# Two transformer layers on one core: the half of the channels taken one token late, by copies between partitions instead of products with shift matrices

## The edit

The late half is no longer made on TensorE. It gets a place in SBUF, in the upper channels of `O`, and SyncE issues three copies for each stream as soon as the last `wo` bank has been added to `Y`: 127 partitions one down, the last partition of three blocks to the first partition of the next, and a row of zeros for the first token. VectorE waits for the three together and reads SBUF where it read PSUM, and normalizes in place. TensorE's turning of the normalized tile waits for VectorE's signal. The load of the next `Y` moves behind both streams' copies in SyncE's list.

```diff
-        shift, carry = R.sb("shift", [P]), R.sb("carry", [P])
+        nothing = R.sb("nothing", [P])
...
+        LATER = [x[:, :, P:D] for x in O]
...
@@ SyncE, in the loop over pairs
                         for s in two:
 
-                            hold(sp, K.sp_passed, *ring.moved(t, ("late", s)))
+                            hold(sp, K.sp_passed, *stored[s].at(t, 0))
+                            sp.wait_ge(*ring.moved(t, ("wo", s, NT // 2 - 1)))
+                            sp.dma_start(LATER[s][1:P], Y[s][0:P - 1, :, P:D]).then_inc(late_in[s].sem, 16)
+                            sp.dma_start(LATER[s][0:1, 1:NT], Y[s][P - 1:P, 0:NT - 1, P:D]).then_inc(late_in[s].sem, 16)
+                            sp.dma_start(LATER[s][0:1, 0], nothing[0:1, :]).then_inc(late_in[s].sem, 16)
+                        for s in two:
+
+                            hold(sp, K.sp_passed, *normed.at(t, s + 1))
                             sp.wait_ge(*yb2.at(t, s + 1))
                             hold(sp, K.sp_passed, *stored[s].at(t, 0))
                             sp.dma_start(Y[s][:], yb[(t + 1) * STREAMS + s]).then_inc(y_in[s].sem, 16)
...
@@ VectorE
-                            v.wait_ge(*ring.ready(t, ("late", s)))
+                            v.wait_ge(*late_in[s].at(t, 48))
...
-                                nc.vector.bn_stats(halves[s][:, i, 1, :], later(s)[:, i, :]).then_inc(*step.up())
+                                nc.vector.bn_stats(halves[s][:, i, 1, :], LATER[s][:, i, :]).then_inc(*step.up())
...
-                                ins = nc.vector.tensor_scalar(O[s][:, i, P:D], later(s)[:, i, :], stats[s][:, i, 0:1], rstd[s][:, i:i + 1], ALU.subtract, ALU.mult)
-                            ins.then_inc(*ring.out(("late", s)))
+                                ins = nc.vector.tensor_scalar(LATER[s][:, i, :], LATER[s][:, i, :], stats[s][:, i, 0:1], rstd[s][:, i:i + 1], ALU.subtract, ALU.mult)
+                            ins.then_inc(*normed.up())
...
@@ TensorE
-                        def shift_late(s):
-
-                            pe.wait_ge(*ring.moved(t, ("wo", s, NT // 2 - 1)))
-                            bank = ring.take(pe, t, ("late", s))
-                            for i in range(NT):
-                                mm = nc.tensor.matmul(bank[:, i * P:(i + 1) * P], shift[:], Y[s][:, i, P:D], start=True, stop=(i == 0))
-                                if i:
-                                    mm = nc.tensor.matmul(bank[:, i * P:(i + 1) * P], carry[:], Y[s][:, i - 1, P:D], start=False, stop=True)
-                            mm.then_inc(*full())
-
                         def turn_normed(s):
-                            pe.wait_ge(*ring.moved(t, ("late", s)))
+                            pe.wait_ge(*normed.at(t, s + 1))
...
-                            if k == LATE_AT:
-                                shift_late(0)
...
-                        shift_late(1)
```

More of the change, by code:

```diff
@@ L1377, in layer_phase @@
                 groups += wo_groups(0)
-            if k == LATE_AT:
-                groups += [(("late", 0), "late")]
             if k == NT_AT:
@@ L1383, in layer_phase @@
         groups += hidden_groups(0, HIDDEN_PARTS[0]) + wo_groups(1)
-        groups += hidden_groups(0, HIDDEN_PARTS[1]) + [(("late", 1), "late")]
+        groups += hidden_groups(0, HIDDEN_PARTS[1])
         w2_groups = lambda s: [(("w2", s, g), "V") for g in range(NT // 2)]
@@ L1389, in layer_phase @@
         groups += w2_groups(1)
-        ring = Ring(R.banks(), groups, R.sem("bank_full"), {"V": R.sem("emptied_V"), "S": R.sem("emptied_S"), "late": R.sem("late_emptied")})
+        ring = Ring(R.banks(), groups, R.sem("bank_full"), {"V": R.sem("emptied_V"), "S": R.sem("emptied_S")})
         g_in, consts, mset, tgs, vones = R.sem("g_in"), R.sem("consts"), R.sem("mask_step"), R.sem("tanh_ready"), R.sem("ones_set")
@@ L1417, in layer_phase @@
         step = Sig(R.sem("vector_step"), STREAMS * 2 * NT)
+        late_in = [Sig(R.sem(f"late_in{s}"), 48) for s in two]
+        normed = Sig(R.sem("y_normed"), STREAMS)
         rs = Sig(R.sem("rstd_ready"), STREAMS)
@@ L1428, in _ @@
                 sp.dma_start(gb[:], A["g_ffn"][1:2].partition_broadcast(P)).then_inc(g_in, 16)
+                sp.wait_ge(consts, 2)
                 for s in two:
@@ L1474, in _ @@
                     nc.gpsimd.memset(plain(OB[s][:, 0:1]), 0.0).then_inc(vones, 1)
-                for x in (mask, shift, carry):
+                for x in (mask, nothing):
                     nc.gpsimd.memset(x[:], 0.0).then_inc(mset, 1)
-                pool.wait_ge(mset, 3)
+                pool.wait_ge(mset, 2)
                 nc.gpsimd.affine_select(out=mask[:, 0, :], in_=mask[:, 0, :], compare_op=ALU.is_ge, fill=FAR, base=0,
@@ L1482, in _ @@
                                         pattern=[[-1, P]], channel_multiplier=1).then_inc(consts, 1)
[L1484 to L1487, removed]
                 with pool.Fori(0, LAYERS) as l:
@@ L1537, in low_hT @@
                             nc.vector.tensor_tensor(low, ring.bank(name)[:], plain(high), ALU.subtract).then_inc(*ring.out(name))
-                v.wait_ge(consts, 4)
+                v.wait_ge(consts, 2)
                 v.wait_ge(tgs, 1)
-                credit(v, q_ready, ring.emptied["late"])
+                credit(v, q_ready)
                 start_ring(v, ring.emptied["V"], ring.rank[("hT", 0, 0)] - 1, lambda: low_hT(-1))
@@ L1608, in add_wo @@
                                 nc.vector.tensor_tensor(part, ring.bank(name)[:].rearrange("p (t d) -> p t d", t=2), part, ALU.add).then_inc(*ring.out(name))
-                        def later(s):
-                            return ring.bank(("late", s))[:].rearrange("p (t d) -> p t d", t=NT)
                         def stats_of(s):
-                            v.wait_ge(*ring.ready(t, ("late", s)))
+                            v.wait_ge(*late_in[s].at(t, 48))
                             first = step.n
@@ L1736, in _ @@
                         new_y(1)
-                        for x in (ssum, clipped, rnorm, q_ready, rd, stat, step, fin, n_low, hid_low, ring.emptied["V"], ring.emptied["late"]):
+                        for x in (ssum, clipped, rnorm, q_ready, rd, stat, step, fin, n_low, hid_low, normed, ring.emptied["V"]):
                             x.close()
@@ L1854, in _ @@
             def _(pe):
-                pe.wait_ge(consts, 4)
+                pe.wait_ge(consts, 2)
                 pe.wait_ge(vones, 3 * STREAMS)
```

## The computation

```python
def shift_token(t):
    t1, t2 = jnp.split(t, 2, axis=-1)
    t2 = jnp.pad(t2, ((0, 0), (1, 0), (0, 0)))[:, :-1]
    return jnp.concatenate([t1, t2], axis=-1)

def _layer(x, wqkv, qs, ksc, wo, lg, lb, w1, b1, w2, b2):
    h = shift_token(x)
    # q, k, v = h @ wqkv; q, k scaled and rotated; attention in windows of 128 tokens -> o
    x = x + o @ wo
    h = shift_token(x)                       # the shift that the change is about
    h = (h - mean(h)) / jnp.sqrt(var(h) + 1e-05) * lg + lb
    h = h @ w1 + b1
    a, g = jnp.split(h, 2, axis=-1)
    h = a * jax.nn.gelu(g, approximate=False)
    return x + h @ w2 + b2
```

## Where the time went without the edit

| what | before |
|---|---|
| median of 3 runs | 2299.33 us |
| the profiled execution's own time | 2298.52 us |
| its span in the profile | 2296.8 us |
| TensorE matmuls busy | 1852.5 us (81%) |
| VectorE busy | 1449.0 us (63%) |
| ScalarE busy | 801.4 us (35%) |
| GpSimd busy | 544.1 us (24%) |
| chain that ended last | TensorE 51%, VectorE 8%, issue 4%, ScalarE 2% |
| mean granted TensorE clock | 0.884 of full speed |

### One profiled run, no edit

The page is one execution under the profiler, slowest core; times in us unless marked ns, Lnnn a source line. Parts: engine busy times, 40 slices in busy tenths (PEclk is TensorE's granted clock), DMA queues, the critical chain, the costliest instruction groups (busy, mean ns, idle before and its releaser), DMA issues.

```text
span 2296.8 us, 37683 instructions
## 1 busy us (share of the span) xinstructions
PE 1852.5 (81%) x11528; PEld 1553.6 (68%) x11528; DVE 1449.0 (63%) x4249; ACT 801.4 (35%) x1635; POOL 544.1 (24%) x481
## 2 busy tenths in 40 slices
PE   7587855026647489999999999978999999999998
PEld 6565645025435369778877877866887787787796
DVE  3378875873116687577568658648656765764864
ACT  2132301001101154346346336425534533632642
POOL 1023221303742260041032113115004112211410
PEclk7588875556778799999999999998999999999999
DMA  6265512103554500010010010040001001001001
GB/s 220 100 178 141 143 63 93 38 0 88 103 110 143 168 28 5 15 39 20 19 39 20 19 39 20 11 133 1 19 19 39 20 19 39 20 19 39 20 11 47
DMA packets 127211, 132.46 MB, mean 58 GB/s; under 512 B 33068, under 2 KB 117760, under 8 KB 125984
## 3 DMA queue, kind: packets, MB, share of 16 engines
q1 hardware_dynamic: 84768, 79.35, 11.5%
q10 hardware_dynamic: 36096, 42.08, 5.3%
q0 software_dynamic: 6144, 8.52, 2.3%
HBM read 82.51 MB, written 47.42 MB: 57 GB/s over the span
## 4 chain that ended last, share of the span: by engine, by line
PE 51%; DVE 8%; issue 4%; ACT 2%; POOL 1%; ACTq 0%; DVEq 0%; POOLq 0%
PE layer_bank L124 11%; PE layer_bank L125 10%; PE layer_bank L126 10%; PE layer_bank L1991 6%; PE layer_bank L1966 4%; PE layer_bank L1980 4%; PE layer_bank L1881 2%; PE layer_bank L1889 1%; DVE layer_ss L1594 1%; DVE layer_scores L1562 1%; PE layer_bank L1907 1%; DVE layer_scores L1563 1%; DVE layer_along_t L1561 1%; DVE layer_o L1628 1%; DVE layer_scores L1636 0%
## 5 line engine op out<-in xcount | busy, mean ns | idle before, releaser
L1808 ACT ACTIVATE layer_scores<-layer_scores,layer_nmax 128x256 f32<-128x256 f32 (+1 forms) x512 | 204.6, 471 | 173.5 <-DVE layer_nmax L1654 173.5
L1513 POOL TENSOR_TENSOR layer_along_t<-layer_along_t,layer_scores 128x1024 f32<-128x1024 f32 x64 | 174.0, 2718 | 376.5 <-DVE layer_scores L1563 372.0
L1991 PE MATMUL layer_bank<-layer_v,layer_probsT 128*128 128x65 f32 x1792 | 213.4, 271 | 0.0
L1991 PEld LDWEIGHTS layer_bank<-layer_v,layer_probsT 128*128 128x128 f32 x1792 | 209.5, 192 | 0.0
L1654 DVE CUSTOM_DVE_ANT_0 layer_scores<-layer_bank,layer_mask 128x256 f32<-128x256 f32 (+1 forms) x512 | 169.4, 387 | 52.6 <-PE layer_bank L1966 51.4
L124 PE MATMUL layer_bank<-layer_wqkv_high,layer_hT 128*128 128x512 f32 x384 | 158.4, 413 | 32.9 <-DVE layer_wqkv_low_r L1548 24.4
L1521 POOL TENSOR_TENSOR layer_o<-layer_y,layer_b 128x1024 f32<-128x1024 f32 x16 | 38.2, 2386 | 535.7 <-DVE layer_y L1608 535.7
L1837 ACT ACTIVATE layer_scores<-layer_bank,layer_b_g 128x512 f32<-128x512 f32 x96 | 66.0, 688 | 266.1 <-PE layer_bank L126 266.0
L126 PE MATMUL layer_bank<-layer_wqkv_high,layer_oT 128*128 128x512 f32 x384 | 154.0, 401 | 0.0
L125 PE MATMUL layer_bank<-layer_wqkv_low_r,layer_hT 128*128 128x512 f32 x384 | 153.5, 400 | 0.0
L124 PE MATMUL layer_bank<-layer_hT,layer_w_high 128*128 128x512 f32 (+1 forms) x384 | 152.9, 398 | 0.0
(11 more groups left out here) (301 smaller groups left out, 4406.8 us busy)
## 6 DMA issues: line engine op xcount, KB each, us to landing
layer_y<-y SPq DMA_DIRECT2D x18, 512.0 KB, 4.1
mlstm_m<-running_max SPq DMA_DIRECT2D x8, 1024.0 KB, 9.2
layer_along_t<-x SPq DMA_DIRECT2D x16, 512.0 KB, 4.4
y<-layer_o ACTq DMA_DIRECT2D x16, 512.0 KB, 3.7
out<-layer_along_t ACTq DMA_DIRECT2D x16, 512.0 KB, 5.5
expert_rows<-router_row ACTq DMA_DIRECT2D x8, 528.0 KB, 4.6
nrm_ctx<-ctx SPq DMA_DIRECT2D x8, 512.0 KB, 7.3
nrm_x<-x SPq DMA_DIRECT2D x8, 512.0 KB, 7.2
```

Of the source, the lines that this page charges most:

```text
L1513: nc.gpsimd.tensor_tensor(T1[i][:], T1[i][:], T2[i], ALU.add).then_inc(*roped.up())
L1808: ins = nc.scalar.activation(x, x, ACT.Exp, bias=nmax[k % RB][:, c:c + 1], scale=-1.0)
L1991: mm = nc.tensor.matmul(bank[:, c * V1:(c + 1) * V1], PT[u % TR][:, c, a, :], V[s][:, w - 1 + a, h, :], start=(a == 0 or w == 0), stop=(a ...
```

## A guess before measuring

TensorE was taken to bound the layer stage. Stops of 32 us a turn, less 3 for lead and 4.4 for products, plus a few for the clock, gave about 28 us a turn, 225 over 8 turns: 2525 us, range 2380 to 2680.

## On the chip

New time over old: 1.0923, so slower.

The changed kernel takes 2515.18 us (median of 4 runs, 2511.45 to 2520.93) against 2302.76 us for the kernel before (4 runs): ratio 1.0923, 95% interval 1.0887 to 1.0958. It is slower by 212 us. All but about 1 us of it is in the eight turns of the layer stage: the first addition to Y starts at 899.4 us, where it started at 898.4 us.

What follows compares the result with a forecast made beforehand.

Steps and rivals of the forecast that it cites:

- The main cause: Layer stage: the 127-partition copy all on one DMA engine stops VectorE, and TensorE soon after; slower given 0.86.
- The length of the copy: Copy VectorE waits for: 508 packets of 25 to 50 ns, some 2 us to start and land, about 22 us.
- The stops: VectorE waiting for the copy: about 14 us in stream 0 and 18 in stream 1, 32 us a turn.
- the sum: Layer stage: stops less lead and products, plus a few for the clock, about 28 us a turn, 225 over 8 turns.
- The lead: Layer stage: the ring's lead was to hide some 3 us of the stops a turn.
- The clock: TensorE after the stops: a falling clock may cost a few us a turn.
- The products taken away: Lines 1907 and 1909 on TensorE: 41 us busy in 8 turns, taken as 35 us, 4.4 us a turn.
- The other side: Rival: copy spread over 16 engines lands in about 4 us, nearly inside both slacks; time 2270 us; chance 12%.

## Afterwards

### Why the prediction was right on the time, with five of its sizes off

**The main cause.** The forecast was a copy of 127 partitions that runs on one DMA engine and makes VectorE, and behind it TensorE, stand still. That held. The kernel with the copy cut into 112 and 15 partitions (the spread kernel), with the same bytes in the same 512-byte rows, takes 2289.95 us against 2515.18 us: 225 us hang on the partition counts alone. The 127-partition copy moved at 19 to 20 GB/s, 26 ns a row. Cut into 94 partitions (which 2 divides) and 33, the set of copies landed 8.1 us after the last addition to Y instead of 16.6 us. The packets of the queue agree: 547 a set with 127 partitions, 577 cut at 112, the difference that one engine against 16 and 15 makes if each engine adds one packet. The Trainium skill, "DMA: Bandwidth & Descriptors", section on why a DMA increments its semaphore by 16, says that the engine count is the largest up to 16 that divides the slowest dimension that is not of size 1, on both sides; the packets of these kernels (1, 2 and 11, 16 and 15 engines) agree with it.

**The length of the copy** was put at 22 us, at 25 to 50 ns a row. It was 16.6 us, at the lower end, 26 ns a row. The 50 ns was taken from the average packet of a queue whose packets carried 936 bytes; a 512-byte row took about half of that.

**The stops** of VectorE were therefore 9.85 us in stream 0 and 13.04 us in stream 1, 22.9 us a turn and 183.5 us in all, not the 32 us a turn that the sum had. This step was mis-sized by the copy's length.

**The lead** of TensorE over VectorE was to hide 3 us of that in a turn. It hid about 1 us at most: with TensorE kept busy and the clock up, a landing 12.3 us later than in the spread kernel cost 11.2 us, and with the copy cut at 94, landings 1.5 and 3.8 us later cost 1.5 and 3.9 us.

**The clock** was allowed "a few" microseconds a turn; the forecast's sum of 28 us leaves 3.4 us for it. It took 8.8 us a turn, and this is the term that made up for the stops. After each of the 16 stops TensorE came back at 1.2 GHz. What that costs is read where one kernel shows both levels at the same place of a turn. Two stretches of a turn hold the stops: the first from the last addition to Y in stream 0 to that in stream 1, the second from there to the second addition of the `w2` result in stream 0. With TensorE kept busy through the stop in stream 1, the second stretch took 37.6 us where the clock stayed at 2.4 GHz and 43.1 us where it fell, and the changed kernel's 41.1 to 43.2 us lie 4.4 us above the lower figure on average. In the first stretch the spread kernel took 27.6 us at 2.4 GHz and 32.0 us in a turn where the clock fell, though VectorE waits for no copy there: 4.4 us. The changed kernel took 42.0 us there, 27.6 us and 9.9 us of later start and 4.5 us. In seven of the eight turns that is 12.5 to 13.8 us of TensorE's work at the lower level; in the one turn with 6.4 us of it the stretch took 39.2 us. Over eight turns the clock comes to some 70 us of the loss.

**The products taken away** were put at 35 us, from the 41 us of busy time on the two lines. They stood in TensorE's way for only 1.61 and 1.48 us a turn, 25 us in all: their busy times overlap, and added up they count the overlap twice. The two stretches of a turn shrank by 1.3 and 1.5 us, 22 us over 8 turns. About 10 us of that went again, as the clock fell in the first stretch of three turns (29.2, 32.0 and 31.9 us instead of 27.6). With the large copy left out it fell there in four turns, in the kernel before in none. That taking the products away let it fall is suggested by these counts and wasn't tested by itself. In the medians the gain is 14 to 15 us: 2304.68 to 2290.81 us with the large copy left out and 2304.68 to 2289.95 us with it spread.

**The other side** was forecast at 2270 us if the copy were spread. Forced to spread, the kernel takes 2290 us. The mechanism of that sentence was right, and its size had the same fault, the 35 us.

The sum: over the kernel before, a turn has 9.9 + 11.2 = 21.1 us of waits that count and 8.8 us of clock, and gives 2.8 us back for the products, 27.1 us or 217 us over 8 turns; the two spans differ by 218 us and the medians by 212 us. The forecast had 32 - 3 = 29 us, 3.4 us and 4.4 us, which is 28. That the two sums agree is luck: stops that were 7.9 us too long stood against a clock term 5.4 us too small and a gain 1.6 us too large. With the measured 16.6 us for the copy and the rest as forecast, it is 21.8 - 3 - 4.4 + 3.4 = 17.8 us a turn and 2441 us.

### What to carry to other kernels

Before a copy is put on a path that an engine waits for, look at the partition count: 127, which no number up to 16 but 1 divides, landed its set 16.6 us after the last addition, and 94, which only 2 divides, 8.1 us after it. Cut the copy into parts whose counts divide well (112 + 15 here): the set landed after 4.3 us and hid under other work, but for 0.7 us in one stream. Price a wait by what stands behind it as well: here the clock fell behind every stop of the changed kernel, and each stop cost its own length and then some 4.4 us for the work that ran at 1.2 GHz. And the busy times of lines that are pipelined into each other are no gain to be added up; read the step of the timeline that would go.

### What the runs showed of the hardware

- A small DMA behind a large one on the same queue kept the engine that issues it. The issue of a copy of 3 rows took 11.6 us behind 508 rows on one engine, and 0.75 us behind the same bytes cut at 112. The issue right behind the 376 rows on two engines took 3.0 us. That a full queue of the shared engine is what holds it fits these numbers, but wasn't shown by itself.
- One DMA engine moved 512-byte rows from partition to partition at 19 to 20 GB/s. The Trainium skill, "DMA: Bandwidth & Descriptors", section "Specifications", gives about 27 GiB/s per engine; with these rows the trace shows about two thirds of it.
- Keeping TensorE busy through a stop didn't reliably keep its clock. The granted clock fell although TensorE ran 42 products of 128x512 back to back in 9.7 us up to 0.7 us before its next work; it stayed up in four other turns with the same program. In the kernel cut at 112 it fell in the first stretch of three turns of eight (0.79 on average in 1660 to 1668 us) and not in the others.
